# Diagonal mask of the attention scores by an identity matmul in the last pair of heads

**Profile.** One profiled execution on the slowest core, in us unless ns is written; L12 is line 12 of the kernel. 1 busy time (PEld: TensorE's weight loads), 2 busy tenths in 40 slices (PEclk: granted clock), 3 DMA queues, 4 the chain that ended last, 5 costly groups with the idle time before them and its releaser, 6 DMA issues.

```text
span 492.6 us, 11369 instructions
## 1 busy us (share of the span) xinstructions
PE 471.5 (96%) x3824; PEld 404.3 (82%) x3824; DVE 425.1 (86%) x724; ACT 362.9 (74%) x686; POOL 300.6 (61%) x357
## 2 busy tenths in 40 slices
PE   2989999999999999999999999999999999999797
PEld 2955788888988898888788998899889988889685
DVE  5469989988998898889998999899989999999655
ACT  1258878887788778877888688878887887683643
POOL 2114697888668866875468857885788556752000
PEclk9999999999999999999999999999999999999999
DMA  6500009531953195362622592249224932000002
GB/s 234 218 1 0 2 16 211 128 87 35 200 119 85 32 201 121 85 128 55 123 63 73 105 201 57 79 100 204 54 80 99 200 68 71 1 2 3 3 14 76
DMA packets 29484, 44.78 MB, mean 91 GB/s; under 512 B 3200, under 2 KB 21120, under 8 KB 29184
## 3 DMA queue, kind: packets, MB, share of 16 engines
q1 hardware_dynamic: 28864, 44.21, 38.5%
q10 hardware_dynamic: 576, 0.00, 0.1%
HBM read 6.46 MB, written 1.05 MB: 15 GB/s over the span
## 4 chain that ended last, share of the span: by engine, by line
PE 81%; DVE 12%; ACT 2%; issue 2%; DMA 2%; SPq 0%; DVEq 0%; ACTq 0%
PE ps L697 22%; PE ps L681 19%; PE ps L663 10%; PE ps L664 10%; PE ps L604 5%; DVE pt_lo L1363 4%; DVE neg_max L1379 4%; PE ps L740 3%; PE ps L599 2%; PE ps L886 2%; DMA arena<-in_wqkv_rows 2%; PE ps L869 2%; PE ps L900 1%; PE ps L574 1%; DVE x L1200 1%
## 5 line engine op out<-in xcount | busy, mean ns | idle before, releaser
L1363 DVE TENSOR_TENSOR pt_lo<-ps,pt_hi 128x512 fp32r<-128x512 f32 x256 | 163.7, 681 | 1.3 <-ACT pt_hi L1040 1.3
L1379 DVE TENSOR_REDUCE neg_max<-ps 128x1 f32<-128x1024 f32 x128 | 156.7, 1224 | 6.5 <-PE ps L668 2.6
L1040 ACT ACTIVATE pt_hi<-ps 128x512 fp32r<-128x512 f32 x256 | 139.3, 596 | 29.4 <-PE ps L681 29.2
L439 POOL TENSOR_SCALAR probs<-probs,inv_sum 128x1024 f32<-128x1024 f32 x128 | 144.6, 1130 | 26.6 <-POOL inv_sum L436 26.6
L697 PE MATMUL ps<-pt_hi,v_slot 128*128 128x256 f32 x512 | 150.0, 324 | 0.0
L1060 ACT ACTIVATE probs<-ps,neg_max 128x1024 f32<-128x1024 f32 x128 | 142.5, 1113 | 6.9 <-DVE neg_max L1379 4.3
L681 PE MATMUL ps<-ident,probs 128*128 128x128 f32 x1024 | 133.7, 273 | 1.5 <-DVE pt_lo L1363 0.9
L681 PEld LDWEIGHTS ps<-ident,probs 128*128 128x128 f32 x1024 | 117.7, 140 | 19.8 <-POOL probs L439 3.0
L697 PE MATMUL ps<-pt_lo,v_slot 128*128 128x256 f32 x512 | 127.8, 282 | 0.0
L436 POOL TENSOR_TENSOR inv_sum<-row_sum,powers 128x1 f32<-128x1 f32 x128 | 70.8, 553 | 83.2 <-ACT probs L1060 83.2
L697 PEld LDWEIGHTS ps<-pt_hi,v_slot 128*128 128x128 f32 x512 | 96.8, 189 | 9.7 <-issue 9.7
(11 more groups left out here) (145 smaller groups left out, 390.4 us busy)
## 6 DMA issues: line engine op xcount, KB each, us to landing
q_st<-arena SPq DMA_DIRECT2D x28, 256.0 KB, 3.8
k_hi<-arena SPq DMA_DIRECT2D x28, 256.0 KB, 4.9
k_lo<-arena SPq DMA_DIRECT2D x28, 256.0 KB, 5.2
v_slot<-v_all SPq DMA_DIRECT2D x14, 512.0 KB, 3.9
arena<-arena SPq DMA_DIRECT2D x28, 256.0 KB, 4.9
f_sb<-in_f SPq DMA_DIRECT2D x2, 1024.0 KB, 10.4
x<-in_tok SPq DMA_DIRECT2D x2, 512.0 KB, 7.7
w_slot<-in_w_pairs SPq DMA_DIRECT2D x8, 128.0 KB, 2.0
```

What stands on the lines that cost most here:

```text
L439: pool.tensor_scalar(probs[:, t % 4, :], probs[:, t % 4, :], inv_sum[:, t % 4:t % 4 + 1], 1.0, ALU.mult, ALU.mult).then_inc(norm_done, 1)
L1040: act.activation(dst, ps[:, transposes_bank(t, a, drain), :].rearrange("p (j c) -> p j c", c=P), ACT.Copy).then_inc(hi_done, 1)
L1363: dve.tensor_tensor(pt_lo[at], ps[:, transposes_bank(t, a, drain), :].rearrange("p (j c) -> p j c", c=P), pt_hi[at].bitcast(F32), ALU.subt ...
L1379: dve.tensor_reduce(neg_max[:, t % 4:t % 4 + 1], ps[:, SCORES + 2 * (t % 2):SCORES + 2 * (t % 2) + 2, :].rearrange("p a c -> p (a c)"), AX ...
```

**Starting point.**

| what | value |
|---|---|
| time, median of three runs | 494.59 us |
| span of the profiled execution | 492.6 us |
| TensorE busy (matmuls) | 471.5 us, 96% |
| VectorE busy | 425.1 us, 86% |
| ScalarE busy | 362.9 us, 74% |
| GpSimd busy | 300.6 us, 61% |
| granted TensorE clock, 389 to 440 us | 1.00 |
| VectorE busy, 340 to 389 us (pair 6) | 44.46 of 49 us |
| VectorE busy, 389 to 440 us (pair 7) | 49.95 of 51 us |
| masks of pair 7, L1371 | 16, mean 291 ns |
| one output product in pair 7 (L740 x8), in the chain | 0.89 us |
| one transpose of x in pair 7 (L772 x4), in the chain | 0.60 us |
| VectorE, normalising two tiles after step 9 (L1200 x2), in the chain | 1.43 us |

**Task.**

```python
dots = jnp.einsum('bhid,bhjd->bhij', q, k) * jnp.exp(temperature)
eye = jnp.eye(n, dtype=bool)
dots = jnp.where(eye, NEG_MAX, dots)
attn = jax.nn.softmax(dots, axis=-1)
out = jnp.einsum('bhij,bhjd->bhid', attn, v)
```

**Patch.** In pair 7 the mask moves from VectorE to TensorE, in the way in which pair 0 already has it. VectorE's maximum then waits for the scores alone. Pairs 1 to 6 stay as they were.

```diff
+        MASKED_BY_PE = (0, 7)
...
-                by_pe = pair.i == 0
+                by_pe = pair.i in MASKED_BY_PE
...
             def maxima(pair, k, t):
                 n = pair.step0 + k * SPH + t
-                if pair.i == 0:
+                if pair.i in MASKED_BY_PE:
                     dve.wait_ge(scores_ready, n + 1)
                 else:
                     dve.wait_ge(masked, n + 1 - 2 * SPH)
...
-                        if pair.i > 0:
+                        if pair.i not in MASKED_BY_PE:
                             mask(pair, k, t)
                         maxima(pair, k, t)
```

**Outcome.** The edit hardly moved the run time (-0.3%).

The changed kernel took 492.84 us (median of 17 runs, 491.96 to 495.63); the kernel before, run beside it, took 494.66 us (17 runs, 493.52 to 496.91). The ratio is 0.997, with a 95% interval from 0.9958 to 0.9981: faster by 0.3%, clear of the noise. The profiled execution's span fell from 492.6 to 490.8 us, at a granted TensorE clock of 1.00 in both.

A forecast was written before the change was run, and what follows sets the result against it. VectorE, then TensorE, limits pair 7; its 47.47 us from step 0's to step 15's transposes becomes 44.4 + 1.05 + 0.5 = 46.0 us. Less 0.07 us for step 0's mask, the gain is about 1.4 us: 493.2 us, between 491.7 and 494.9.

The forecast's parts named there:

- within 0.5%: Whole kernel: the case that the time changes by no more than 0.5% either way, chance 0.81.
- Which engine leads where: Pair 7 before the change: VectorE limits from about 394 to 426 us at about 3.05 us per step, then TensorE.
- What the matmul costs: Pair 7: masking on TensorE adds 0.07 us to its 2.76 us step, giving 2.83 us, as pair 0 shows.
- What VectorE saves: Pair 7, steps with statistics: VectorE's step loses about 0.23 us, from about 3.05 to 2.82 us, level with TensorE.
- The sum on TensorE's side: Pair 7, transposes of step 0 to step 15: 44.4 + 1.05 + 0.5 = 46.0 us, a gain of 1.5 us.
- The queue of 44.4 us: Pair 7, TensorE's own work: 15 x 2.76 = 41.4 us plus about 3.0 us for output products and x transposes.
- The stretch of 47.47 us: Pair 7 before the change: from the transposes of step 0 at 390.87 us to those of step 15 at 438.34 us.
- What would be left of the waits: Pair 7 after step 9: about 0.5 us of waits stays, where VectorE normalises for 1.43 us with slack under 1 us.
- The way to the other side: Pair 7, steps 9 to 12: normalisation keeps VectorE's waits, TensorE's added 1.1 us cancels nearly all gain; 495.0 us.

**Why the prediction was right.**

The forecast was 493.2 us, a gain of 1.4 us, with "within 0.5%" as the likeliest case; the kernel took 492.84 us, and its span is 1.8 us shorter.

**The main cause.** The change takes an instruction off VectorE in the steps of pair 7 in which VectorE set the pace. There TensorE's transposes waited until VectorE had made the low parts of the step before: 3.05 us in a step with layer norm statistics against 2.76 us of TensorE's own, and 2.0 us of waits in the first ten steps together. With no mask on either engine in pair 7 the distance from the transposes of its step 0 to those of its step 15 fell from 47.31 to 44.69 us; TensorE's matmul gives back 0.92 us of these 2.62, which leaves the measured 1.70 us (45.61). With VectorE's mask put back beside TensorE's it was 47.52 us again, and 495.23 us in all.

**Which engine leads where: right.** Before, the chain of waits went through VectorE in steps 1 to 9 and into step 10, and through TensorE from 426 us on; after, it goes through TensorE everywhere but for 5 us ahead of the first output product, where it goes through ScalarE and GpSimd. With TensorE masking only in steps 10 to 15, the kernel took 494.58 us, no gain in time, and the distance was shorter by 0.22 us only.

**What the matmul costs: right.** 0.07 us a step, read from pair 0, came out at 0.92 us for 15 steps (0.06 each) in pair 7, and at 0.070 us for each of the 96 steps of pairs 1 to 6 when these got it as well (6.70 us).

**What VectorE saves: mis-sized.** The prediction took "about 0.23 us from VectorE's step, to 2.82 us", the mask's own share of the chain. The two engines were to come out level. The mask cost 0.34 us: a step with statistics took 3.05 us with it, and 2.71 us is left without it (2.91 us, less the 0.20 of an unused addition that stood in it). Without it VectorE was ahead of TensorE: with no mask on either engine the steps with statistics took TensorE's 2.76 us, not 2.82. The forecast did not suffer from this, since TensorE's 2.83 us set the pace at either size. The missing part was the wait for completion. The maximum reads what the mask wrote, so it started only when the mask was complete, where VectorE's other neighbours overlap. An addition of the same size with nothing waiting for it brought back 0.80 us of the mask's 1.91; the same addition with a wait behind it brought back 1.83. The Trainium skill, in "VectorE: DVE Perf Modes", section "The DRAIN you can't avoid", says of a chain of copies that "the semaphore costs nothing extra here". This case's traces do not agree for a 128x128 addition: the wait behind it took the step from 2.91 to 3.03 us, and the measurement decides.

**The sum on TensorE's side: right in total, loose in its terms.** The queue of 44.4 us before was too high, as an x transpose counts 0.44 us and not the 0.60 taken; the two products and two transposes are 2.66 us, not 3.0. The stretch of 47.47 us mixed two views, whose starts differ by 0.16 us (438.34 in the chain, 438.18 in the timeline). The waits were therefore 3.25 us and not 3.1, and not all of them were for VectorE: 0.63 us lay in step 10, ahead of an output product, which started 0.14 us after GpSimd had ended the sum that it reads (421.89 and 421.75 us). Forecast for the stretch after was 46.0 us, measured 45.61, and the 0.34 us too much for products and x transposes is nearly all of the difference.

**What would be left of the waits: the size right by luck, the reason wrong.** About 0.5 us was to stay after step 9, where VectorE normalises two tiles. What stayed is 0.53 us in step 10 (4.25 us, less 2.83 and 0.89), and the trace puts it on GpSimd. TensorE's output product there waits for the sum of two halves of the output, which GpSimd ends at 420.34 us, 0.15 us before the product starts. The kernel without any mask in pair 7 has the same wait (0.64 us). The transposes wait for VectorE nowhere after step 9.

**The way to the other side: wrongly priced, and it did not come.** It had the waits at steps 9 to 12 stay as they were and the time end at 495.0 us. In the kernel before, steps 10 to 15 held 17.71 - 16.46 = 1.25 us of the 3.25 us of waits (17.71 us long, 5 x 2.76 + 2.66 us of work). Had they stayed, 2.0 us would still have gone for 1.1 us of matmuls, and the time would have been about 493.7 us, under the kernel before and not over it. They went down to about 0.55 us.

**What to carry to other kernels.**

Two engines can be busy alike over a stage, here 49.97 and 49.95 of 51 us, and even over the whole kernel two busy engines can lead in different stages: moving work from one to the other pays only in the stage where the giver sets the pace, here 1.7 us in one pair, while the same move in the six pairs where TensorE led cost 6.7 us. Price an instruction by the length of the whole step with and without it, not by its own share: one whose result the same engine needs next also costs the overlap with its neighbours, here 0.34 us for a mask that counted 0.21. And when reading a wait, check by their end times which of the possible releasers came last, since that decides what is worth removing.

**What the runs showed of the hardware that was not expected.**

- A wait of VectorE for its own preceding instruction costs time even in an unbroken queue: 0.12 us a step behind an addition of 128x128 from PSUM that took 0.28 us (2.91 to 3.03 us), 1.03 us over the pair.
- A VectorE addition with both inputs in SBUF took 0.28 us when it started ahead of GpSimd's 128x1024 multiplication, and 0.87 us when it started inside it, ending 0.13 us after GpSimd did. Eleven of 16 started so, and each ended 0.13 to 0.15 us after GpSimd's instruction. The like addition with one input in PSUM took 280 ns on average. The Trainium skill, in "SBUF — State Buffer", section "SBUF: two separate sides", says that a VectorE instruction with two SBUF inputs and a GpSimd instruction reading SBUF exclude each other for the whole instruction. The trace agrees with it here where VectorE's instruction starts second. Where GpSimd's started second, 0.11 us behind, it took 1.17 us against its usual 1.12.
